# A scan spread more evenly over an expert loop, with a reordered preamble, keys summed in blocks of 32 rows, and a head norm done by halves

## The chip, the cores and the metric

The kernel runs on all 8 cores of one Trainium2 chip, and each core computes one of the 8 sequences of the batch. The metric is the device time of the slowest core, in microseconds (us). Engines are named PE (matmul), DVE (vector), ACT (scalar), POOL (GpSimd) and SP (which only issues DMAs).

## The reference

A token mixer in the style of RWKV with a scan in both directions, an expert layer over the layer-normed input, and then a second layer (two attentions and another expert layer), which the change doesn't touch. Cut to what matters:

```python
xc = conv3(x); dx = xc - x                       # T=512 tokens, D=256
xxx = x + dx * maa_x
m = einsum('btfc,fcd->fbtd', tanh(xxx @ maa_w1), maa_w2)
xw, xk, xv, xr, xg = (x + dx * (maa_f + m[f]) for f in ...)
r, k, v = xr @ Wr, xk @ Wk, xv @ Wv; g = silu(xg @ Wg)
decay = exp(-exp(time_decay + tanh(xw @ decay_w1) @ decay_w2))
# per head (16 heads, K=16 keys, 16 values): S = decay*S + k v^T, forward;
# and the same backward, each without / with its own token; y[v] = sum_k r[k] S[k, v]
y = (y_fwd + y_bwd) * sigmoid(dx @ gate_w + gate_b)
yn = (y - mean_head) / sqrt(var_head + 64e-5) * ln_w + ln_b
mixer = (yn * g) @ Wo
# experts: E=8, hidden 704, the 2 best of 8 for each token, weighed by their raw scores
experts = sum_k score_k * ((silu(x @ W1[e_k]) * (x @ W2[e_k])) @ W3[e_k])
```

## The kernel before

**Preamble.** The input is normed on DVE, turned by PE, and `dx` and `xxx` are made. Matrix products in float32 precision are done with three float16 products each: a high half (ACT copies it into float16) and a low half (`L570` on DVE for the first 128 channels, `L459` on POOL for the second 128). `mixed(i)` on DVE makes the five mixed inputs in the order `MIX = [2, 0, 1, 3, 4]`, from PE's small products `mix` (`L1005`). The `UNITS` (`L964`, 128 output channels each) follow on PE: gate, v, tw, k, decay, r, g. `rank_scores` and `find_slots` on DVE choose the two experts of each token and its row in a scratch list, PE counts the chosen (`L987` to `L992`, in bank 7), and POOL writes the tokens to the list with 8 indirect DMAs (`scatter_tokens`, `L467`). Tile `r` lies over the normed tokens that these DMAs read, so ACT's copy of unit r waits for them. SP stores v and loads it again, repeated over partitions (`load_values`, 8 DMAs of 64 KB for each group, `L369`).

**Expert loop.** `NJ = 15` jobs of 128 tokens with one expert's weights each (1408 KB `up_w`, 768 KB `down_w`, three buffers each), in 30 steps s; step s is half s % 2 of job s // 2. The last 7 jobs have weights chosen at run time, fetched by POOL (`gather_weights`, `L475` and `L479`); SP fetches the others. In each step PE runs `up(s)` (`L1046`), `down` of the job before (`L1072`) and `turn_hidden(s-1)` (`L1057`); ACT takes the silu (`L838`), and DVE multiplies (`product(s)`, `L671`). `up(s)` waits for `product(s-2)`.

**Scan.** It rides in the same loop. There are `NG = 16` groups of 2 values, with 3 pieces each (48 pieces) on DVE:

```python
            for s in range(STEPS):
                piece(2 * s)
                ...
                product(s)
                piece(2 * s + 1)
```

Pieces 0 and 1 of a group are a scan in each direction (`L692`, `L694`), piece 2 adds both (`L699`), forms the next group's outer product (`L681`) and weighs by r (`L705`). Two pieces in each step end the scan in step 23. PE then sums over the 16 keys with two matmuls (`sum_keys`, `L1092`) against a 0/1 matrix 128 wide, all accumulated in bank 7. After both halves of the channels are gated (`gate_y`, `L711`), both are turned by PE, normed together on DVE (steps 26 to 28: `L719` to `L736`), turned back, and go through `mixer_out` (`L1120`) after the last step. Rows of the second layer's weights (`FFN1`, four pieces of 768 KB) are loaded in steps 22 to 25 (the code's `FFN1_STEPS`), split into halves by ACT (`L936`) and POOL (`L510`). `load_consts1` in step 25 loads 1536 KB and 18 smaller tensors.

**End of the layer.** Each job's output is stored (`store_y`), POOL gathers the rows of each token (`gather_outputs`, `L489`, 8 indirect DMAs), and DVE adds them to the residual (`combine`, `L766`).

What sets the order is the code, engine by engine: each engine runs its own list in order, and semaphores do the rest. Names in the profile carry `b_` ahead; `consts` holds r, k, w (the decay) and v, and `ffn` the preamble's weights.

## Time and profile before

| | |
|---|---|
| time, median of 3 runs (lowest to highest) | 416.17 us (414.56 to 417.24) |
| the profiled execution's own time | 417.73 us |
| its span (core 3, the slowest; the others 407.6 to 411.1) | 416.0 us |
| PE busy | 355.1 us (85%) |
| DVE busy | 278.6 us (67%) |
| ACT busy | 154.6 us (37%) |
| POOL busy | 80.2 us (19%) |
| moved by DMA | 60.48 MB |

The span is from the first to the last instruction of the core; the time has 1.7 us more around it. A share of busy time is a mean over stages with different limits, so the rows below are by stage. Matmuls overlap, so the space between two starts tells more than a duration. A float32 matmul appears as two records.

### The profile page before, as it was taken

What the parts mean: (1) busy time and instruction counts of PE and PEld (TensorE: products, weight loads), DVE (VectorE), ACT (ScalarE), POOL (GpSimd) and SP (SyncE); (2) the same over time, 40 slices, a digit from 0 to 9 for tenths busy, and PEclk for the clock granted to TensorE, in tenths of its full rate; (3) what the DMA queues carried; (4) which work ended last, traced back from release to release, by engine and by line L of the source; (5) the groups of instructions that cost most, each with busy time, mean ns of one, the idle gap of its engine ahead of it and who ended that gap; (6) DMA issues with size and microseconds to landing.
All of it is one profiled execution on the core that took longest, in us unless ns stands there. A gap on an engine that the chain in (4) does not pass through costs nothing. (4 is left out here: it accounts for less than half of the span.)

```text
span 416.0 us, 5443 instructions; the slowest of 8 cores (407.6 to 416.0 us)
## 1 busy us (share of the span) xinstructions
PE 355.1 (85%) x1928; PEld 216.3 (52%) x1928; DVE 278.6 (67%) x439; ACT 154.6 (37%) x302; POOL 80.2 (19%) x80
## 2 busy tenths in 40 slices
PE   0885688989999999999869793299999999998996
PEld 0521235655666656666446472145534445867675
DVE  3879755999999999999912433649895334166012
ACT  1352363222212222122423430074386554366751
POOL 3375520000001222122474006330000000030000
PEclk9995699999999999999997897578999999999999
DMA  6995778899998899993499912100000000000001
GB/s 167 249 296 205 176 140 238 234 294 212 275 298 247 250 240 254 337 261 148 154 269 314 321 54 77 36 0 2 0 2 2 2 2 0 2 0 2 2 2 52
DMA packets 22107, 60.48 MB, mean 145 GB/s; under 512 B 6256, under 2 KB 12944, under 8 KB 20032
## 3 DMA queue, kind: packets, MB, share of 16 engines
q1 hardware_dynamic: 18864, 42.09, 36.9%
q0 software_dynamic: 2784, 17.70, 13.9%
q8 instruction: 16, 0.26, 0.3%
q10 hardware_dynamic: 432, 0.34, 0.3%
q14 instruction: 11, 0.09, 0.1%
HBM read 54.08 MB, written 6.03 MB: 144 GB/s over the span
## 5 line engine op out<-in xcount | busy, mean ns | idle before, releaser
L1046 PE MATMUL b_bank<-b_up_w,b_xgT 128*128 128x384 f32 (+2 forms) x300 | 83.2, 426 | 7.2 <-DMA b_up_w<-in_ffn_up,b_weight_row 6.6
L1046 PEld LDWEIGHTS b_bank<-b_up_w,b_xgT 128*128 128x128 f32 x300 | 55.2, 196 | 35.4 <-issue 11.5
L1072 PE MATMUL b_bank<-b_down_w,b_work 128*128 128x256 f32 x180 | 47.9, 394 | 0.3
L838 ACT ACTIVATE b_work<-b_bank 128x384 f32<-128x384 f32 (+1 forms) x30 | 13.9, 463 | 80.6 <-PE b_bank L1046 80.6
L1627 ACT ACTIVATE b_prob<-b_bank 128x384 f32<-128x384 f32 (+1 forms) x72 | 35.4, 542 | 14.5 <-PE b_bank L1809 14.3
L692 DVE TENSOR_TENSOR_SCAN b_fwd<-consts,b_kv 128x512 f32<-128x512 f32 x32 | 38.8, 1213 | 0.0
L694 DVE TENSOR_TENSOR_SCAN b_bwd<-b_kv,consts 128x511 f32<-128x511 f32 x32 | 38.3, 1196 | 0.0
L1072 PEld LDWEIGHTS b_bank<-b_down_w,b_work 128*128 128x128 f32 x180 | 31.2, 192 | 9.4 <-issue 6.3
L1092 PE MATMUL b_bank<-b_fwd,b_key_sum 128*128 128x512 f32 x64 | 30.9, 606 | 6.0 <-DVE b_fwd L705 6.0
L1706 PE MATMUL b_bank<-b_xh,ffn 128*128 128x512 f16 x96 | 31.5, 392 | 0.0
L671 DVE TENSOR_TENSOR b_work<-b_work,b_bank 128x384 f32<-128x384 f32 (+1 forms) x30 | 15.2, 506 | 24.0 <-ACT b_work L838 23.9
L1805 PE MATMUL b_bank<-b_qT,b_kz 96*128 96x192 f16 (+4 forms) x128 | 27.3, 273 | 2.2 <-ACT b_prob L1627 2.0
L964 PE MATMUL b_bank<-b_work 128*128 128x512 f16 x66 | 21.0, 487 | 5.2 <-issue 3.5
L1809 PE MATMUL b_bank<-consts 128*128 128x128 bf16 (+1 forms) x128 | 23.9, 230 | 0.0
L1759 PE MATMUL b_bank<-ffn,b_hid 128*128 128x256 f32 x96 | 22.7, 382 | 0.0
L699 DVE TENSOR_TENSOR b_fwd<-b_fwd,b_bwd 128x1024 f32<-128x1024 f32 x16 | 21.8, 1365 | 0.3
L845 ACT ACTIVATE b_work<-b_bank 128x384 f32<-128x384 f32 x30 | 14.7, 491 | 19.6 <-PE b_bank L1057 18.3
L681 DVE TENSOR_TENSOR b_kv<-consts,b_v_rep 128x1024 f32<-128x1024 f32 x16 | 19.5, 1219 | 3.5 <-ACT b_g L883 3.5
L475 POOL DMA_INDIRECT b_up_w<-in_ffn_up,b_weight_row x7 | 8.6, 1234 | 68.4 <-PE b_bank L1046 67.0
L479 POOL DMA_INDIRECT b_down_w<-in_ffn_down,b_weight_row x7 | 12.4, 1777 | 44.5 <-PE b_bank L1072 43.9
L1805 PEld LDWEIGHTS b_bank<-b_qT,b_kz 96*128 96x128 f16 x128 | 12.3, 97 | 16.4 <-ACT b_prob L1627 11.1
L1821 PE MATMUL b_bank<-b_prob,b_v 128*32 128x64 f32 (+5 forms) x352 | 20.1, 325 | 0.4 <-ACT b_prob L1627 0.2
(254 smaller groups left out, 560.9 us busy)
## 6 DMA issues: line engine op xcount, KB each, us to landing
b_up_w<-in_ffn_up SPq DMA_DIRECT2D x8, 1408.0 KB, 8.9
b_v_rep<-scratch_v SPq DMA_DIRECT2D x128, 64.0 KB
b_down_w<-in_ffn_down SPq DMA_DIRECT2D x8, 768.0 KB, 11.3
b_v_rep<-in_ffn_up SPq DMA_DIRECT2D x4, 768.0 KB, 6.7
scratch_xg<-b_zeros SPq DMA_DIRECT2D x1, 1920.0 KB, 14.5
b_xg<-scratch_xg SPq DMA_DIRECT2D x15, 128.0 KB
scratch_yg<-b_work SPq DMA_DIRECT2D x15, 128.0 KB
ffn<-in_ffn_down SPq DMA_DIRECT2D x1, 1536.0 KB, 19.1
```

What stands on the lines that cost most here:

```text
L692: dve.tensor_tensor_scan(fwd[:, n % 2, j, :], w[:, c, :], kv[:, n % 2, j, :], 0.0, ALU.mult, ALU.add).then_inc(scanned, 1)
L694: dve.tensor_tensor_scan(bwd[:, j, T - 2::-1], kv[:, n % 2, j, T - 1:0:-1], w[:, c, T - 1:0:-1], 0.0, ALU.add, ALU.mult).then_inc(scanned, 1)
L699: dve.tensor_tensor(fwd[:, n % 2], fwd[:, n % 2], bwd[:], ALU.add).then_inc(summed, 1)
L964: ins = pe.matmul(ps, ww, vv, start=first and n == 0, stop=last and n == 2)
L1046: ins = pe.matmul(ps[:, to:to + size], xgT[:, j % 2, c], up_w[:, j % NW, c, first:first + size], start=c == 0, stop=c == C2 - 1)
L1072: ins = pe.matmul(bank[6][:, 0:D], hidT[0:size, j % 2, m], down_w[0:size, j % NW, m], start=m == 0, stop=m == HT0 - 1)
L1092: ins = pe.matmul(bank[7][:], key_sum[:, K - 1 - value:K - 1 - value + P], fwd[:, n % 2, j], start=value == 0, stop=value == K - 1)
L1627: act.activation(prob[i % 2][:, heads[0]:heads[0] + len(heads), 0:width], src, ACT.Exp, scale=0.25).then_inc(s["exp_out"], 1)
L1706: ins = pe.matmul(ps, w, v, start=first and n == 0, stop=last and n == 2)
L1759: ins = pe.matmul(bank[4 + t // 2][:, t % 2 * D:t % 2 * D + D], hid[:, m, cols], down1[:, m], start=n == 0, stop=n == MT1 - 1)
L1805: pe.matmul(ps, kz[0:R6, h, i * P:(i + 1) * P], qT[0:R6, 2 * j + h // 2, start:start + width], start=True, stop=False)
L1809: ins = pe.matmul(ps[:, 0:masked], identb, mask[:, 0:masked], start=False, stop=True)
```

## The change

Eight edits.

1. **Order of the preamble.** PE runs five of the `mix` products between the two gate units, the counts are copied out of bank 7 at once (`keep_counts`), and `find_slots` moves from behind `mixed(0)` to behind `mixed(2)`. The 8 scatters stand in two lots of 4, behind the low halves 2 and 3 instead of behind the low half 0.
2. **Scan ahead.** The first outer product waits for unit decay instead of unit g; 4 pieces run ahead of `product(0)`, the other 44 are spread over 28 steps (1 or 2 in each) instead of 2 in each of 24.
3. **Key sums.** Each of the two matmuls of a group writes 32 rows instead of 128, in two different blocks of rows, each block accumulating over 4 values. The rows of y come out in another order, for which the gate's and v's weights are permuted as they are split.
4. **Head norm by half.** The first 128 channels are turned from step 16 on, one tile a step within `turn_hidden`, and centred in step 20; the second half comes after the last step. One square root on ACT serves both, also after the last step.
5. **Second layer's weights.** Their pieces move to step 27 (two loads) and to steps 28 and 29; their low halves move from POOL to DVE. The 1536 KB tensor is loaded in step 15.
6. `load_consts1` moves to step 28, ahead of the loads of pieces 2 and 3.
7. `mixer_out` and the residual are split by half and by tile.
8. The zero fill of the scratch list takes 4 KB packets from `bwd` instead of 1 KB from `zeros`.

```diff
-        Y_FROM = (PIECES + 1) // 2
-        FFN1_STEPS = [Y_FROM + n for n in (-2, -1, 0, 1)]
+        AHEAD, SCAN_STEPS = 4, 28
+        pieces_upto = [AHEAD + (PIECES - AHEAD) * s // SCAN_STEPS for s in range(SCAN_STEPS + 1)]
+        SUM_STEPS = [step_of(3 * n + 2) + 1 for n in range(NG)]
+        FIRST_HALF = SUM_STEPS[NG // 2 - 1] + 1
+        FFN1_STEPS = [SCAN_STEPS, SCAN_STEPS + 1]
...
@@ SP
-                if s == Y_FROM + 1:
+                if s == step_of(3 * NG - 4) + 1:
+                    load_ffn1(0)
+                    load_ffn1(1)
+                if s == 15:
+                    sp.dma_start(keep["down1"], a["ffn1_down"]).then_inc(consts1_in, 16)
+                if s == SCAN_STEPS:
                     load_consts1()
+                if s in FFN1_STEPS:
+                    load_ffn1(2 + FFN1_STEPS.index(s))
@@ POOL
             for i in range(len(MIX)):
                 low_mixed(i)
-                if i == 0:
-                    scatter_tokens()
-            for s in range(STEPS + 2):
-                j, odd = divmod(s + 3, 2)
-                if odd == 0 and E0 <= j < NJ:
-                    gather_weights(j)
-                if s in FFN1_STEPS:
-                    i = FFN1_STEPS.index(s)
-                    pool.wait_ge(ffn1_h_made, i + 1)
-                    pool.tensor_tensor(FFN1[i][2], stage1[:, i % 2], FFN1[i][1], ALU.subtract).then_inc(ffn1_l_made, 1)
+                if i in (2, 3):
+                    scatter_tokens(i - 2)
+            for j in range(E0, NJ):
+                gather_weights(j)
@@ DVE
-            dve.wait_ge(unit_out, unit_end["g"])
+            dve.wait_ge(unit_out, unit_end["decay"])
             outer(0)
+            for q in range(AHEAD):
+                piece(q)
             for s in range(STEPS):
-                piece(2 * s)
-                if s == 13:
+                some = range(pieces_upto[s], pieces_upto[s + 1]) if s < SCAN_STEPS else ()
+                for q in some[:1]:
+                    piece(q)
+                product(s)
+                for q in some[1:]:
+                    piece(q)
+                if s == FIRST_HALF:
                     gate_y(0)
-                if s == Y_FROM + 1:
+                if s == FIRST_HALF + 6:
+                    center_heads(0)
+                    variance_heads(0)
+                if s == SCAN_STEPS:
                     gate_y(1)
-                product(s)
-                piece(2 * s + 1)
+                    low_ffn1(0)
+            low_ffn1(1)
+            center_heads(1)
+            variance_heads(1)
+            head_factors()
+            for c in range(C2):
+                norm_heads(c)
+            low_ffn1(2)
+            for c in range(C2):
+                gate_heads(c)
+            low_ffn1(3)
             residual()
@@ ACT
+                if s == STEPS - 1:
+                    act.wait_ge(yT_ps, 1)
+                    copy_y_half(1, slice(0, T), bank[7][:])
                 if s >= 3 and s % 2:
                     copy_y((s - 3) // 2)
...
+                if s == STEPS:
+                    act.wait_ge(var_made, 3)
+                    act.activation(gn[:, 2], gn[:, 1], ACT.Sqrt, bias=eps[:, 0:1], scale=1.0 / K).then_inc(yt_out, 1)
+                    high_ffn1(2)
+            for c in range(C2):
+                scale_back(c)
+            high_ffn1(3)
@@ PE
                 for j in range(VQ):
-                    value = q * VQ + j
-                    ins = pe.matmul(bank[7][:], key_sum[:, K - 1 - value:K - 1 - value + P], fwd[:, n % 2, j],
-                                    start=value == 0, stop=value == K - 1)
+                    rows, at = divmod(q + j * (K // VQ), 4)
+                    ins = pe.matmul(bank[7][32 * rows:32 * rows + 32], key_sum[:, KEPT - HC * at:KEPT - HC * at + 32],
+                                    fwd[:, n % 2, j], start=at == 0, stop=at == 3)
```

**PE, preamble, before:** from the last units of the gate to the first products of the loop's inputs. `L987` to `L992` are the counts, `L1005` the `mix` products, `L964` the units.

```order
L964 MATMUL b_bank<-b_work 128x512 x12
L987 MATMUL b_bank<-b_chosen,b_earlier 128x32
L989 MATMUL b_bank<-b_chosen,b_ones 128x24
L989 MATMUL b_bank<-b_chosen,b_ones 128x16
L989 MATMUL b_bank<-b_chosen,b_ones 128x8
L992 MATMUL b_bank<-b_chosen,b_ones 128x8 x4
L1005 MATMUL b_bank<-ffn 128x512 x8
L964 MATMUL b_bank<-b_work 128x512 x30
```

The same place in the changed kernel (`L1017` are the units, `L1058` the `mix` products):

```order
L1017 MATMUL b_bank<-b_work 128x512 x6
L1058 MATMUL b_bank<-ffn 128x512 x5
L1017 MATMUL b_bank<-b_work 128x512 x6
L1040 MATMUL b_bank<-b_chosen,b_earlier 128x32
L1042 MATMUL b_bank<-b_chosen,b_ones 128x24
L1042 MATMUL b_bank<-b_chosen,b_ones 128x16
L1042 MATMUL b_bank<-b_chosen,b_ones 128x8
L1045 MATMUL b_bank<-b_chosen,b_ones 128x8 x4
L1058 MATMUL b_bank<-ffn 128x512 x3
L1017 MATMUL b_bank<-b_work 128x512 x30
```

Five of the eight products have moved ahead of the second gate unit and of the counts.

**DVE, start of the expert loop, before:** `L671` is `product`.

```order
L681 TENSOR_TENSOR b_kv<-consts,b_v_rep 128x1024
L692 SCALAR_TENSOR_TENSOR b_fwd<-consts,b_kv 128x512
L694 SCALAR_TENSOR_TENSOR b_bwd<-b_kv,consts 128x511
L671 TENSOR_TENSOR b_work<-b_work,b_bank 128x384
L692 SCALAR_TENSOR_TENSOR b_fwd<-consts,b_kv 128x512
L694 SCALAR_TENSOR_TENSOR b_bwd<-b_kv,consts 128x511
```

And in the changed kernel, where `L697` is the outer product, `L710` and `L712` the scans, `L717` and `L724` the adding and the weighing, and `L687` is `product`:

```order
L697 TENSOR_TENSOR b_kv<-consts,b_v_rep 128x1024
L710 SCALAR_TENSOR_TENSOR b_fwd<-consts,b_kv 128x512
L712 SCALAR_TENSOR_TENSOR b_bwd<-b_kv,consts 128x511
L710 SCALAR_TENSOR_TENSOR b_fwd<-consts,b_kv 128x512
L712 SCALAR_TENSOR_TENSOR b_bwd<-b_kv,consts 128x511
L717 TENSOR_TENSOR b_fwd<-b_fwd,b_bwd 128x1024
L697 TENSOR_TENSOR b_kv<-consts,b_v_rep 128x1024
L724 TENSOR_TENSOR b_fwd<-b_fwd,consts 128x1024
L710 SCALAR_TENSOR_TENSOR b_fwd<-consts,b_kv 128x512
L712 SCALAR_TENSOR_TENSOR b_bwd<-b_kv,consts 128x511
L710 SCALAR_TENSOR_TENSOR b_fwd<-consts,b_kv 128x512
L712 SCALAR_TENSOR_TENSOR b_bwd<-b_kv,consts 128x511
```

The next row in either is a `product`: before, the first of them stood behind one piece, and now it stands behind five (the four ahead and the first of step 0).

**DVE, end of the expert loop, before:** the norm of all heads and the last two products.

```order
L730 TENSOR_REDUCE b_gn<-b_kv 128x64
L671 TENSOR_TENSOR b_work<-b_work,b_bank 128x384
L734 RECIPROCAL b_gn<-b_gn 128x64
L736 TENSOR_TENSOR b_kv<-b_kv,b_gn 128x1024
L671 TENSOR_TENSOR b_work<-b_work,b_bank 128x320
L742 TENSOR_TENSOR b_kv<-b_kv,b_g 128x512 x2
L748 TENSOR_TENSOR x_tok<-b_bank,x_tok 128x512 x2
```

In the changed kernel (`L730` is now `gate_y(1)`, `L821` the low halves of the second layer's weights, and `L687` the last product):

```order
L730 SCALAR_TENSOR_TENSOR b_y<-b_gate,b_bank 128x512
L821 TENSOR_TENSOR ffn<-b_v_rep,ffn 128x1536
L687 TENSOR_TENSOR b_work<-b_work,b_bank 128x320
L821 TENSOR_TENSOR ffn<-b_v_rep,ffn 128x1536
L738 TENSOR_REDUCE b_gn<-b_xnT 128x32
L740 TENSOR_SCALAR b_gn<-b_gn 128x32
L742 TENSOR_TENSOR b_xnT<-b_xnT,b_gn 128x512
L747 TENSOR_TENSOR b_tw<-b_xnT 128x512
L749 TENSOR_REDUCE b_gn<-b_tw 128x32
L753 RECIPROCAL b_gn<-b_gn 128x64
L757 TENSOR_TENSOR b_xnT<-b_xnT,b_gn 128x512 x2
L821 TENSOR_TENSOR ffn<-b_v_rep,ffn 128x1536
```

The norm of the second half and three of the four low halves now stand behind the last product or just ahead of it.

## Rows read from the trace of the kernel before

**Rows 1.** Busy time by stretch: us, then each engine (instructions), PE's granted clock, DMA share, GB/s

```profile
0.00:67.00 67.00, 42.01 (x139) 17.10 (x139) 43.95 (x83) 26.49 (x45) 28.95 (x40) 0.87 0.80 207
73.00:204.00 131.00, 126.80 (x508) 82.26 (x506) 129.83 (x131) 29.96 (x70) 17.52 (x11) 1.00 0.89 254
204.00:234.00 30.00, 21.32 (x84) 14.24 (x84) 12.02 (x12) 12.20 (x20) 15.97 (x8) 0.89 0.84 254
```

**Rows 2.** Timeline of PE in the preamble: start, us, what, idle before it

```profile
35.90 3.77 PE L1005 MATMUL b_bank<-ffn 32*128 32x512 f32 x6 [5.69 <-DVE b_slot_id L653]
...
47.76 7.00 PE L964 MATMUL b_bank<-b_work 128*128 128x512 f16 x18 [3.48 <-issue]
...
66.96 2.82 PE L1046 MATMUL b_bank<-b_up_w,b_xgT 128*128 128x384 f32 x8 [0.56 <-ACT b_xgT L854]
```

**Rows 3.** Timeline of DVE in the preamble

```profile
32.10 0.28 DVE L622 SCALAR_TENSOR_TENSOR b_fit<-b_rank,b_sc 128x32 f32<-128x32 f32 x2
...
36.79 1.40 DVE L580 SCALAR_TENSOR_TENSOR ffn<-b_bank,b_vecs,ffn 128x512 f32<-128x512 f32 x2
38.11 0.68 DVE L570 TENSOR_TENSOR b_work<-ffn,b_work 128x512 f16<-128x512 f32 x1
```

**Rows 4.** Timeline of POOL in the preamble: first scatter, and what follows the eighth

```profile
36.15 1.21 POOL L467 DMA_INDIRECT scratch_xg<-consts,b_slot_id  x1 [2.08 <-DVE b_slot_id L653]
...
46.46 1.16 POOL L459 TENSOR_TENSOR b_work<-ffn,b_work 128x512 f16<-128x512 f32 x1
```

**Rows 5.** Timeline of SP's issues before the loop

```profile
46.36 11.83 SPq L369 DMA_DIRECT2D b_v_rep<-scratch_v  x24
58.24 1.36 SPq L352 DMA_DIRECT2D b_xg<-scratch_xg  x3
```

**Rows 6.** Timeline of PE: starts of two steps, then of a key sum

```profile
87.27 2.74 PE L1046 MATMUL b_bank<-b_up_w,b_xgT 128*128 128x384 f32 x8
...
96.05 1.88 PE L1092 MATMUL b_bank<-b_fwd,b_key_sum 128*128 128x512 f32 x4
97.77 2.74 PE L1046 MATMUL b_bank<-b_up_w,b_xgT 128*128 128x384 f32 x8
```

**Rows 7.** Groups of DVE instructions, 66 to 210 us: busy, mean ns, idle before

```profile
L692 DVE TENSOR_TENSOR_SCAN b_fwd<-consts,b_kv 128x512 f32<-128x512 f32 x32 | 38.8, 1213 | 0.0
...
L699 DVE TENSOR_TENSOR b_fwd<-b_fwd,b_bwd 128x1024 f32<-128x1024 f32 x16 | 21.8, 1365 | 0.3
...
L671 DVE TENSOR_TENSOR b_work<-b_work,b_bank 128x384 f32<-128x384 f32 x13 | 7.0, 537 | 0.8 <-ACT b_work L838 0.8
```

**Rows 8.** Timeline of PE in the second layer: four products of 32 rows, next start

```profile
306.64 1.06 PE L1821 MATMUL b_bank<-b_prob,b_v 128*32 128x512 f32 x8
307.64 0.34 PE L1805 MATMUL b_bank<-b_qT,b_kz 96*128 96x384 f16 x1
```

**Rows 9.** Timeline of PE at the loop's end and the second layer's start

```profile
233.79 4.54 PE L1046 MATMUL b_bank<-b_up_w,b_xgT 128*128 128x384 f32 x8 [2.91 <-DMA b_up_w<-in_ffn_up,b_weight_row]
...
267.38 2.35 PE L1857 MATMUL b_bank<-ident,b_xn 128*128 128x128 f32 x8 [14.61 <-DVE b_xn L1324]
```

**Rows 10.** Two more stretches, columns as in rows 1

```profile
150.00:170.00 20.00, 19.05 (x78) 12.41 (x77) 19.97 (x21) 4.36 (x11) 7.12 (x4) 1.00 1.01 269
...
230.00:240.00 10.00, 7.09 (x23) 4.29 (x22) 3.85 (x6) 4.29 (x7) 0.00 (x0) 0.83 0.98 320
```

**Rows 11.** DMA issues: KB each, median us from issue to landing

```profile
b_up_w<-in_ffn_up SPq DMA_DIRECT2D x8, 1408.0 KB, 8.9
...
b_up_w<-in_ffn_up,b_weight_row POOLq DMA_INDIRECT x7, 14.2
```

**Rows 12.** Page, costliest groups: the key sums

```profile
L1092 PE MATMUL b_bank<-b_fwd,b_key_sum 128*128 128x512 f32 x64 | 30.9, 606 | 6.0 <-DVE b_fwd L705 6.0
```

**Rows 13.** Timeline of ACT: a high half of the second layer's weights

```profile
223.77 1.48 ACT L936 ACTIVATE ffn<-b_v_rep 128x1536 f16<-128x1536 f32 x1 [8.06 <-DMA b_v_rep<-in_ffn_up]
```

**Rows 14.** Timeline of POOL: the first gather of outputs

```profile
252.01 0.97 POOL L489 DMA_INDIRECT b_fwd<-scratch_yg,b_slot_id  x1 [23.57 <-DMA scratch_yg<-b_work]
```

More of the change, by code:

```diff
@@ L138, in layer_zero, with step_of @@
         PIECES = 3 * NG
-        Y_FROM = (PIECES + 1) // 2
-        FFN1_STEPS = [Y_FROM + n for n in (-2, -1, 0, 1)]
-        assert Y_FROM + 5 < STEPS
+        AHEAD, SCAN_STEPS = 4, 28
+        pieces_upto = [AHEAD + (PIECES - AHEAD) * s // SCAN_STEPS for s in range(SCAN_STEPS + 1)]
+        def step_of(piece):
+            return -1 if piece < AHEAD else next(s for s in range(SCAN_STEPS) if piece < pieces_upto[s + 1])
+        SUM_STEPS = [step_of(3 * n + 2) + 1 for n in range(NG)]
+        FIRST_HALF = SUM_STEPS[NG // 2 - 1] + 1
+        assert SUM_STEPS[NG - 1] == SCAN_STEPS == STEPS - 2
+        FFN1_STEPS = [SCAN_STEPS, SCAN_STEPS + 1]
+        NH = TT * HC
         GATE = 3 * P
@@ L448, in low_weight @@
                 pool.wait_ge(weight_h_made, SPLIT.index(what) + 1)
-                high, low = weight_halves[what]
+                high, low = split_to[what]
                 pool.tensor_tensor(low, weights[what], high, ALU.subtract).then_inc(weight_l_made, 1)
@@ L744, in residual @@
             def residual():
-                dve.wait_ge(wo_ps, TT)
-                for h in range(2):
-                    own.add(dve.tensor_tensor(x_tok[:, 2 * h:2 * h + 2], bank[1 + 2 * h][:].rearrange("p (t n) -> p t n", n=D),
-                                              x_tok[:, 2 * h:2 * h + 2], ALU.add))
+                for t in range(TT):
+                    dve.wait_ge(wo_ps, t + 1)
+                    own.add(dve.tensor_tensor(x_tok[:, t], bank[t][:, 0:D], x_tok[:, t], ALU.add))
@@ L825, in high_weight @@
                 act.wait_ge(weight_in[what], 16)
-                act.activation(weight_halves[what][0], weights[what], ACT.Copy).then_inc(weight_h_made, 1)
+                act.activation(split_to[what][0], weights[what], ACT.Copy).then_inc(weight_h_made, 1)
             def high_mixed(i):
@@ L1113, in turn_yn, with turn_back @@
                 ins.then_inc(yT_ps, 1)
[L1115 to L1117 removed]
+            def turn_back(c):
+                pe.wait_ge(yn_made, c + 1)
                 for t in range(TT):
[L1119 to L1122 removed]
+                    ins = pe.transpose(bank[5 + 2 * c][:, t * P:(t + 1) * P], xnT[:, c, t * P:(t + 1) * P], ident[:])
+                ins.then_inc(yT_ps, 1)
@@ L1124, in _, with mixer_out @@
+            def mixer_out(c):
+                pe.wait_ge(y_gated_made, c + 1)
+                for t in range(TT):
+                    ins = pe.matmul(bank[t][:, 0:D], y[:, c, t * P:(t + 1) * P], wo0[:, c], start=c == 0, stop=c == C2 - 1)
+                    if c == C2 - 1:
+                        ins.then_inc(wo_ps, 1)
             unit(0)
+            pe.wait_ge(mixer_in, 16 * 6)
+            pe.wait_ge(t5_out, 2)
+            mix(MIXED[:5])
             unit(1)
             count_chosen()
-            pe.wait_ge(mixer_in, 16 * 5)
```

215 lines of the change are left out of this document (108 added, 107 removed).

## The prediction

> **What bounds the kernel now.** I read the stretches first, then each engine's timeline at their seams. The second layer (267 to 416 us) isn't touched, so the question is when it starts: its first product on PE is at 267.38 us [rows 9]. Ahead of it lie three parts.
>
> The preamble runs to the first product of the loop, at 66.96 us [rows 2]; PE is busy for 42.01 of these 67 us, at a mean clock of 0.87 [rows 1]. The reader should see one knot in it. PE idles 5.69 us until `find_slots` has read bank 7, and shortly after runs at 1.2 GHz: 18 records of units take 7.00 us, 0.39 each [rows 2]. POOL's 8 scatters fill 36.15 to 46.46, and the low half that the next units need comes right behind them [rows 4].
>
> In the scan's part of the loop, 73 to 204 us, DVE is busy for 129.83 of 131 us, PE for 126.80 [rows 1]: both are nearly full, but DVE is the bound, since PE's idle time ahead of the key sums, 6.0 us, is waiting for DVE [rows 12]. From 204 to 234 us DVE has 12.02 us of work, PE 21.32 and a clock of 0.89 [rows 1], with 2.91 us of waiting for the weights in front of step 28 [rows 9]. The scan ends early, and the steps behind it are held up by something else.
>
> **The change, part by part.** *Preamble (edits 1, 2, 8).* `find_slots` takes 36.79 - 32.10 = 4.7 us of DVE, and the first low half follows at 38.11 [rows 3]. Moved two mixed inputs later, it no longer stands ahead of that half; but `mixed(1)` and the copies on ACT still do, and I place the half at 32.3 instead of 38.1, and unit v at 33.3. The slots then come at about 41 instead of 35.7, so the scatters run in two lots from 41.5 to 46.5 and from 47.7 to 52.8 with one low half (1.16 us [rows 4]) between; the last low half, which unit g needs, can start only at 52.8. So g's products run from 54 to 57, at full clock, ACT's copies end near 59.3, and step 0 starts at 60.3 instead of 66.96: -6.7. SP issues its 24 value loads in 11.83 us [rows 5], now from about 41.2 to 53.0, and then waits for the last scatter's landing (about 55.5) to load tokens; they land by 59, just in time. If PE stays at 1.2 GHz through k, r and g, 18 records cost 7.00 instead of about 4.1, so the gain shrinks to about 4. The reordered preamble adds no other work but a copy of 128x72 and some tiny ones, 0.2 us each.
>
> *Scan ahead.* DVE can start its first outer product near 52 (by the same walk, w is ready at 50.4), where it stood behind unit g, a microsecond ahead of step 0. Outer and four pieces are 1.14 + 3 x 2.25 + 3.41 = 11.3 us (spacing of starts 1.13 per 512-column scan, 1.14 for each 1024-column operation; their means, 1.21 and up [rows 7], hold the overlap). That ends at 63.6, when the first silu is ready. All of it is cover under the preamble. `product(0)` stands behind one more piece, at 65.9, so step 2 starts at 66.7 instead of 72.7: -6.0 carried into the loop.
>
> *The loop, steps 2 to 27.* Two steps without a key sum take 96.05 - 87.27 = 8.78 us of PE, 4.39 a step, and a key sum 97.77 - 96.05 = 1.72 [rows 6]. For the new form I take the nearest row: four matmuls of 32 output rows and 512 columns, in four different blocks, take 307.64 - 306.64 = 1.00 us [rows 8], where one alone, by the 1.72 for two, is 0.86. So matmuls in different blocks run side by side. The two of a key sum lie in different blocks too, hence 1.0 at most instead of 1.72; the other end is 1.72, if the two don't overlap. I take 1.0, as the row is of the same type and length. PE: 26 x 4.39 + 14 x 1.0 + 0.45 for four turns (0.11 each, as in a step's three) = 128.6 us. DVE, from 66.4: a group is 4 scans and 3 wide operations, 7.93 us, 126.9 in all; 13.5 are done by then; the rest, 27 products (0.42 apart), `gate_y` (0.65) and the first half's norm (2.9: four operations of 512 columns at half of 1.14 and a small one, with their waits) make 128.3, up to 194.7. So PE would reach step 28 at 195.3, with DVE at 194.7: nearly equal, and I add 1 us for each waiting on the other in turn. Before, these steps ran from 72.7 to 233.8, 161.1 us.
>
> The Trainium skill, "TensorEngine Tiling (Array Packing)", section Key Properties, says that different tiles can load weights and multiply in parallel, and that changing the tiling mode drains TensorE, which speaks against switching to 32 rows and back 16 times. The trace bears out the first, and has room for the second in its 1.00 us against 0.86. With no drain the 14 key sums would take 12 us, with the measured excess 14.
>
> *DMA.* Two steps need 1408 + 768 KB of weights [rows 11], 1.86 groups of values of 512 KB less three loaded ahead (some 480 KB), and 256 KB of tokens and outputs: 2.98 MB. In 2 x 4.9 us that is 304 GB/s. The trace shows 269 at a share of 1.01, and 320 at 0.98 [rows 10]; so the loop would run at the edge of what DMA has delivered. The gathered weights land after 14.2 us in the median [rows 11], and the loop asks for them 4 steps after the buffer is free, 19.6 us. The 1536 KB in step 15 cost 5 us of DMA besides. In all, 39 MB have to land between 58 and 195 us, 285 GB/s; at 269 it takes 145 us, 8 more. I take 3 us between nothing and 8. The bound below is 0, since DMA can't help. POOL no longer has operations of the second layer's weights between the gathers, so the wait of 2.91 and the 1.2 GHz behind it (4.54 us for a step's half instead of 2.74 [rows 6, 9]) go.
>
> Sum: steps 2 to 27 take 128.6 + 1 + 3 = 132.6 us, -28.5.
>
> *The tail.* Here the change pays back. ACT's copy of the last output stands behind the square root, which waits for DVE's norm of the second half, and behind a high half of 1.48 us [rows 13] whose load waits for consts and for an earlier low half. From the start of step 28: the last product at +8.7, low half 1 and its high half at +12.0, norm +15, root and high half +17, copy +18. Before, step 28 started at 233.79 and the store's gather began at 252.01, 18.2 later [rows 9, 14]; now 18 + 2.9 for the store = +20.9, to +22.5 if the load of the third weight piece is late. Of the rest (gathers, combine, 15.4 us to 267.38) nothing changes, but DVE's residual ends later and `mixer_out` runs at 1.2 GHz; I give it 1 us. In all +4, between +2 and +9. What hides DVE's low halves (1.8 us each) is the gathers' own 10 us.
>
> Sum: -6.0 - 28.5 + 4 = -30.5. The profiled execution took 417.73, so 387.2; it stood 1.56 above the median of the runs, so I forecast **386 us** against 416.17.
>
> **The rivals.**
> *A, the forecast*, with its own spread of the three terms: 380 to 391, chance 0.55.
> *B, key sums don't overlap.* The two matmuls of a key sum, each with a weight load of its own and only two of them, may run one after the other: 14 x 0.72 + 1 = 11 us more, 397. Against it stands the 1.00 us of rows 8. Chance 0.08.
> *C, DMA holds the loop.* At 269 GB/s or less for the whole loop, or with weights landing late after step 15, 5 us more than my 3 and 1.8 of 1.2 GHz behind each of one to three waits: 391 to 400, about 395. For it: shares of 1.01 at 269 [rows 10]. Against it: at a clock of 1.00 and with PE busy for 126.80 of 131 us, the loop before never waited for weights up to 204 us [rows 1], and the 14.2 us of a gather leave 5 of the 19.6. Chance 0.22.
> *D, better than forecast.* No slip by DMA, the tail at +2, slowest core closer to the others: 376 to 380. Chance 0.11.
> *E, slower than before.* The weights of all 7 gathered jobs come late as step 28's did: each costs a wait of 2.91 us and 1.8 of 1.2 GHz behind it [rows 6, 9], 4.7 x 7 = 33 us on top of 386: 419, and it decides from a delivery below 39 MB in 168 us = 232 GB/s. The change asks DMA for more per us, and eight cores ask at once; but 320 GB/s were delivered when asked [rows 10]. Chance 0.03.
> That the change doesn't do what it says is B. A further 0.01 is for 400 to 412 from several of these.
>
> **How the numbers follow.** The forecast is A's. The range takes A, C and most of B and D: 378 to 399, leaving out half of D's chance, E and some of B. A measurement of this kernel can tell about 1%, 4 us. Faster by more than that: A, B, C and D, 0.96. Slower by more: 0.03. Within: 0.01.
>
> **What would show it.** Step 0 should start near 60, with no idle of 5 us ahead of the `mix` products. Key sums should take 1.0 us from start to start (1.7 says B). Steps should be 4.9 us apart with DVE over 95% busy, and step 28 should start near 199; idle time in front of `up` put down to weights says C or E. From step 28 to the second layer should take 37 to 38 us instead of 33.6, with ACT's last output copy behind the root. The forecast is wrong if the preamble's clock stays low to its end, or if SP's queue of consts delays the third weight piece past the norm.

## The result, and the profile after

The changed kernel takes **396.83 us** in the median of 4 runs (395.53 to 397.96) against 416.41 for the kernel before in the same session: a ratio of **0.9551, 95% interval 0.9518 to 0.9585**. The profiled execution took 397.96, with a span of 396.2 on core 4, the slowest (the others 385.1 to 395.2). The forecast was 386, so of 30 us expected some 19.6 came. The forecast's own spread (rival A) was 380 to 391 us; the measured time lies outside it, in the 391 to 400 of rival C. (In the traces of one later run, with two pieces ahead, cores 6 and 7 had a lower clock than the others; of it only cores 0 to 5 are read.)

Where each core stands at four points, as a mean over the 8 cores, in us (the forecast was worked out for the slowest core):

| | step 0 | step 2 | step 28 | layer one's first product | steps 2 to 28 | tail |
|---|---|---|---|---|---|---|
| before | 65.4 | 71.1 | 230.9 | 263.1 | 159.8 | 32.2 |
| after | 62.8 | 70.7 | 205.8 | 244.3 | 135.1 | 38.5 |
| after, core 4 | 65.5 | 72.4 | 210.1 | 248.8 | 137.7 | 38.7 |
| forecast | 60.3 | 66.7 | 199.3 | 236.9 | 132.6 | 37.6 |

The stretches of core 4, with the columns of [rows 1]:

```profile
0.00:65.00 65.00, 40.81 (x138) 16.42 (x138) 53.13 (x93) 26.50 (x45) 29.26 (x39) 0.89 0.82 206
72.00:163.00 91.00, 91.00 (x408) 59.40 (x408) 84.99 (x88) 24.34 (x59) 9.30 (x8) 1.00 1.00 289
163.00:175.00 12.00, 7.95 (x25) 5.08 (x22) 11.83 (x14) 1.61 (x5) 1.33 (x2) 0.75 1.02 328
175.00:210.00 35.00, 35.00 (x154) 22.47 (x152) 28.00 (x30) 8.90 (x21) 8.90 (x5) 0.99 0.66 216
210.00:249.00 39.00, 22.65 (x88) 15.67 (x87) 24.65 (x45) 12.43 (x16) 10.96 (x11) 0.76 0.52 165
```

Up to 163 us PE is busy for all of 91.00 us and DVE for 84.99: the bound has gone from DVE to PE. The third row is new: 12 us in which PE works 7.95, at a clock of 0.75.

**Key sums.** PE's timeline; the two matmuls of a group now take 0.98 us from start to start, 1.72 in [rows 6]:

```profile
76.93 1.05 PE L1152 MATMUL b_bank<-b_fwd,b_key_sum 128*32 128x512 f32 x4
77.91 2.60 PE L1099 MATMUL b_bank<-b_up_w,b_xgT 128*128 128x320 f32 x12
```

**Preamble.** PE's timeline, the counterpart of [rows 2], and the row of ACT that PE waited for:

```profile
51.58 2.76 PE L1017 MATMUL b_bank<-b_work 128*128 128x512 f16 x12 [0.85 <-issue]
58.92 4.86 PE L1017 MATMUL b_bank<-b_work 128*128 128x512 f16 x12 [4.58 <-ACT consts L927]
...
65.48 2.82 PE L1099 MATMUL b_bank<-b_up_w,b_xgT 128*128 128x384 f32 x8 [0.57 <-ACT b_xgT L896]
```

```profile
58.27 1.08 ACT L927 ACTIVATE consts<-b_bank 128x512 f32<-128x512 f32 x2 [4.47 <-DMA scratch_xg<-consts,b_slot_id]
```

The idle of 5.69 us ahead of `mix` is gone, but a new one stands ahead of unit g. Its products (row at 58.92) reuse r's bank, and ACT's copy of r waits until the last scatter has landed, because `xn_tok`, which the scatters read, lies in r. After this idle time the granted clock is 0.56: 12 records take 4.86 us there, against 2.76 in the row at 51.58.

**The stall.** PE's timeline near step 20, then SP's queue before it, then DMA issues in a window of 3 us around these (KB, median us to landing, here of one load):

```profile
163.57 2.85 PE L1099 MATMUL b_bank<-b_up_w,b_xgT 128*128 128x384 f32 x8
...
170.47 0.66 PE L1141 MATMUL b_bank<-ident,b_xg 128*128 128x128 f32 x2 [4.05 <-issue]
...
174.12 3.35 PE L1099 MATMUL b_bank<-b_up_w,b_xgT 128*128 128x320 f32 x12
```

```profile
143.16 0.63 SPq L436 DMA_DIRECT2D ffn<-in_ffn_down  x1
143.83 0.64 SPq L371 DMA_DIRECT2D b_xg<-scratch_xg  x1
```

```profile
b_xg<-scratch_xg SPq DMA_DIRECT2D x1, 128.0 KB, 26.5
```

PE turns the tokens at 170.47. They were asked for at 143.83, right behind the 1536 KB of the second layer's down weights, and landed 26.5 us later, at 170.3. The profile names "issue", but the times meet. Behind the wait PE runs at a granted clock of 0.61 (170.4 to 177.3 us), so `up` takes 3.35 us (174.12) where it takes 2.60 at 77.91. All seven other cores wait for tokens too, 1.57 to 3.33 us at a time: core 2 for this load and for the next one, the others for the next one alone, which landed 24.8 to 26.9 us after its issue on cores 0 to 3.

**The tail.** The last down product on PE, ACT behind it, POOL's first gather and PE's first product of the second layer:

```profile
223.52 1.76 PE L1132 MATMUL b_bank<-b_down_w,b_work 128*128 128x256 f32 x6 [0.58 <-ACT b_work L887]
...
248.80 2.35 PE L1913 MATMUL b_bank<-ident,b_xn 128*128 128x128 f32 x8 [10.58 <-DVE b_xn L1380]
```

```profile
227.18 0.35 ACT L998 ACTIVATE b_gn<-b_gn,b_eps 128x64 f32<-128x64 f32 x1 [2.41 <-DVE b_gn L749]
227.62 1.48 ACT L966 ACTIVATE ffn<-b_v_rep 128x1536 f16<-128x1536 f32 x1
229.01 0.36 ACT L902 ACTIVATE b_work<-b_bank 128x256 f32<-128x256 f32 x1
```

```profile
231.80 1.42 POOL L508 DMA_INDIRECT b_fwd<-scratch_yg,b_slot_id  x1 [30.67 <-DMA scratch_yg<-b_work]
```

As forecast, the last copy of y (229.01) stands behind the root and a high half, 3.7 us after its product's end; the gather comes 21.7 us behind step 28 (forecast 20.9 to 22.5).

### The profile page after: what moved, and what is told of

It is laid out like the page before. It is cut to its first block and busy times, and to the rows that moved or that the text cites. A ratio compares the mean times of both kernels' runs of the same rounds, so it can differ in the third digit from the quotient of the medians.

```text
span 396.2 us, 5474 instructions; the slowest of 8 cores (385.1 to 396.2 us)
## 1 busy us (share of the span) xinstructions
PE 342.8 (87%) x1928; PEld 207.8 (52%) x1928; DVE 284.3 (72%) x453; ACT 152.9 (39%) x303; POOL 68.1 (17%) x75
## 3 DMA queue, kind: packets, MB, share of 16 engines
q1 hardware_dynamic: 17616, 42.09, 38.7%
## 5 line engine op out<-in xcount | busy, mean ns | idle before, releaser
L1099 PE MATMUL b_bank<-b_up_w,b_xgT 128*128 128x384 f32 (+2 forms) x300 | 81.1, 418 | 0.6 <-ACT b_xgT L896 0.6
L1099 PEld LDWEIGHTS b_bank<-b_up_w,b_xgT 128*128 128x128 f32 x300 | 52.8, 192 | 32.0 <-issue 14.0
L1132 PE MATMUL b_bank<-b_down_w,b_work 128*128 128x256 f32 x180 | 49.0, 402 | 1.2 <-ACT b_work L887 1.2
L710 DVE TENSOR_TENSOR_SCAN b_fwd<-consts,b_kv 128x512 f32<-128x512 f32 x32 | 38.8, 1213 | 0.0
L712 DVE TENSOR_TENSOR_SCAN b_bwd<-b_kv,consts 128x511 f32<-128x511 f32 x32 | 38.3, 1196 | 0.0
L1017 PE MATMUL b_bank<-b_work 128*128 128x512 f16 x66 | 21.7, 491 | 11.1 <-ACT consts L927 6.2
L1762 PE MATMUL b_bank<-b_xh,ffn 128*128 128x512 f16 x96 | 30.4, 379 | 0.0
L687 DVE TENSOR_TENSOR b_work<-b_work,b_bank 128x384 f32<-128x384 f32 (+1 forms) x30 | 15.2, 508 | 14.8 <-ACT b_work L880 14.8
L887 ACT ACTIVATE b_work<-b_bank 128x384 f32<-128x384 f32 x30 | 14.7, 490 | 28.1 <-PE b_bank L1110 23.7
L494 POOL DMA_INDIRECT b_up_w<-in_ffn_up,b_weight_row x7 | 9.6, 1374 | 67.8 <-PE b_bank L1099 65.9
L1017 PEld LDWEIGHTS b_bank<-b_work 128*128 128x128 f16 x66 | 7.3, 119 | 26.1 <-issue 15.5
L1877 PE MATMUL b_bank<-b_prob,b_v 128*32 128x64 f32 (+5 forms) x352 | 20.1, 325 | 0.4 <-ACT b_prob L1683 0.2
L498 POOL DMA_INDIRECT b_down_w<-in_ffn_down,b_weight_row x7 | 9.9, 1415 | 58.5 <-PE b_bank L1132 58.5
L717 DVE TENSOR_TENSOR b_fwd<-b_fwd,b_bwd 128x1024 f32<-128x1024 f32 x16 | 19.5, 1220 | 0.2
L1555 DVE RECIPROCAL b_den<-b_bank 128x16 f32<-128x16 f32 x8 | 2.1, 258 | 24.5 <-PE b_bank L1891 24.5
## 6 DMA issues: line engine op xcount, KB each, us to landing
b_up_w<-in_ffn_up SPq DMA_DIRECT2D x8, 1408.0 KB, 11.9
```

The lines of the kernel that those rows point to most:

```text
L710: dve.tensor_tensor_scan(fwd[:, n % 2, j, :], w[:, c, :], kv[:, n % 2, j, :], 0.0, ALU.mult, ALU.add).then_inc(scanned, 1)
L712: dve.tensor_tensor_scan(bwd[:, j, T - 2::-1], kv[:, n % 2, j, T - 1:0:-1], w[:, c, T - 1:0:-1], 0.0, ALU.add, ALU.mult).then_inc(scanned, 1)
L717: dve.tensor_tensor(fwd[:, n % 2], fwd[:, n % 2], bwd[:], ALU.add).then_inc(summed, 1)
L1017: ins = pe.matmul(ps, ww, vv, start=first and n == 0, stop=last and n == 2)
L1099: ins = pe.matmul(ps[:, to:to + size], xgT[:, j % 2, c], up_w[:, j % NW, c, first:first + size], start=c == 0, stop=c == C2 - 1)
L1132: ins = pe.matmul(bank[6][:, 0:D], hidT[0:size, j % 2, m], down_w[0:size, j % NW, m], start=m == 0, stop=m == HT0 - 1)
```

## The experiments

Eleven kernels ran. Ratios are to the kernel before; 0.001 is 0.42 us. Positions are means of the 8 cores, as in the table above.

**1. r's copy freed.**

```diff
-        xn_tok = r.rearrange("p c t -> p (c t)").rearrange("p (t n) -> p t n", n=D)
+        xn_tok = up_w[:, NW - 1].rearrange("p c n -> p (c n)")[:, 0:TT * D].rearrange("p (t n) -> p t n", n=D)
...
-                if what == "r" and c == 0:
-                    act.wait_ge(scattered, 16 * 2 * TT)
```

> The changed kernel, but the scattered tokens are made in a buffer of their own (part of the third gate-and-up weight buffer, which is filled later) and no longer in r, so ScalarE's copy of r doesn't wait for the last scatter to land; nothing else is changed. Theory: in the changed kernel unit g's products waited 4.58 us for that copy, and the copy 4.47 us for the landing of the scatter (core 4), which is most of the 5.2 us by which step 0 came later than forecast. Then the wait ahead of unit g falls below 1 us, unit g starts near 54.5 on core 4 and step 0 at 61 to 62.5 there (65.48 in the changed kernel), and the time falls by 2 to 4 us, to 393 to 395. Rival: the tokens themselves (loaded only when the scatter has landed, issued at 58.2) or the weights arrive no earlier, so step 0 stands where it was, or the scan's first pieces, which don't start earlier than the decay units, pass the 4 us on to step 2: then unit g moves and the time stays within 1 us of 396.8.

Ratio 0.9554 (0.9515 to 0.9593): no change. Step 0 came at 61.1 (62.8), step 2 at 69.5 (70.7), but steps 2 to 28 took 137.0 (135.1). The rival held in its number, and its reason only in part: the scan's pieces hold step 2 on five cores, but step 2 did come 1.2 us earlier, and what the preamble gave, the stall took back (5.39 us on core 4, 4.05 before). The copy's wait is gone, and two others take its place. PE on core 4, then on core 3:

```profile
55.52 4.09 PE L1015 MATMUL b_bank<-b_work 128*128 128x512 f16 x12 [3.44 <-POOL b_work L479]
```

```profile
64.36 1.05 PE L1150 MATMUL b_bank<-b_fwd,b_key_sum 128*32 128x512 f32 x4 [1.64 <-DVE b_fwd L724]
...
69.28 0.55 PE L1108 MATMUL b_bank<-ident,b_work 128*128 128x128 f32 x3 [1.12 <-DVE b_work L687]
```

Unit g then waits for the low half that POOL makes behind its scatters, and on five cores step 2 waits for DVE, which on core 3 has outer product, four pieces and product(0) from 54.97 to 69.2. On the other three (0, 4 and 6) step 2 follows step 0 after PE's own 6.93 us.

**2. The 1536 KB at step 28.**

```diff
-                if s == 15:
-                    sp.dma_start(keep["down1"], a["ffn1_down"]).then_inc(consts1_in, 16)
...
             def load_consts1():
+                sp.dma_start(keep["down1"], a["ffn1_down"]).then_inc(consts1_in, 16)
```

> The changed kernel, but the load of layer one's down weights (1536 KB) is issued by SP at the head of the load of layer one's constants (step 28) and not in step 15; nothing else is changed. Theory: in the changed kernel this load stands in SP's queue ahead of the tokens of the pairs of steps 18 to 22, whose landing takes up to 26.5 us there, and TensorE waits for them near step 20 (4.05 us and, on other cores, 2.6 to 3.3) and runs at 1.2 GHz behind that. Then no wait over 1 us for tokens is left in steps 2 to 28, these steps take 131 to 134 us (137.7), step 28 starts near 204 on core 4, and the time falls by 3 to 6 us, to 391 to 394. Rival: all 16 DMA engines are full in this stretch anyway (share 1.00 to 1.02), so the wait only moves to another transfer (weights of an even step or of a gathered pair) or the load's 1536 KB, now in the tail, are late for layer one: the time stays within 1.5 us of 396.8 or goes above it.

Ratio 0.9509 (0.9477 to 0.9540), 1.7 us less than the change, which the intervals don't separate. The trace does: no wait over 1 us is left in the loop, and steps 2 to 28 take 130.8 us on seven cores and 131.3 on the eighth. The tail takes 42.7 (38.5). ACT and PE in it, core 4:

```profile
224.19 1.48 ACT L965 ACTIVATE ffn<-b_v_rep 128x1536 f16<-128x1536 f32 x1 [5.11 <-DMA b_v_rep<-in_ffn_up]
```

```profile
228.22 5.33 PE L1170 MATMUL b_bank<-b_rwkv_wo,b_y 128*128 128x256 f32 x16 [5.79 <-DVE b_y L761]
```

The third weight piece is now the load that is late in the same queue, and the last copy of y stands behind it on ACT. Theory and rival both held, each in its stretch; the time fell by less than the 3 to 6 us of the theory.

**3. The 1536 KB at step 22.** `if s == 22:` in place of `if s == 15:`, nothing else.

> The changed kernel, but the load of layer one's down weights (1536 KB) is issued in step 22 and not in step 15, behind the last tokens of the loop in SP's queue. Theory: with the load at step 28 the loop's stall near step 20 was gone (steps 2 to 28 took 131 us in place of 137.7), but ScalarE then waited 5.11 us for stage-1 weights in the tail, ahead of the last copy of y, so nearly all was given back. In the changed kernel the DMA engines are only 0.66 busy from 175 to 210 us; a load issued in step 22 (near 172) fits in there: no wait for tokens over 1 us in the loop, steps 2 to 28 in 131 to 133 us, the tail from step 28 to layer one's first matmul in 38 to 39.5 us as in the changed kernel, and the time falls by 4 to 7 us, to 390 to 393. Rival: the values' loads, which stand behind it in the same queue, are then late for VectorE, which waits 2 to 5 us in steps 23 to 27: the time falls by less than 2 us.

Ratio **0.9400 (0.9342 to 0.9458)**, 6.3 us below the change, within the 4 to 7 of the theory. Steps 2 to 28 take 130.8 on all cores (131.1 on one), the tail 39.1. PE never stands still, core 4:

```profile
72.00:163.00 91.00, 91.00 (x405) 58.83 (x404) 87.39 (x90) 24.51 (x60) 9.70 (x8) 1.00 0.99 289
163.00:202.00 39.00, 39.00 (x174) 25.83 (x174) 38.43 (x43) 9.81 (x24) 6.29 (x6) 1.00 0.89 286
```

The same bytes in the same loop, at 289 GB/s up to 163 us as before: it was where the load stands, not the amount, that made the stall. The move changes two things at once, what stands behind the load in SP's queue and the stretch that it falls into (from 142 to 172 us the DMA share is 1.01 here even without it; from 175 to 210 us it was 0.66 in the changed kernel), and no run changes one of them alone. The landings speak for the queue: in the changed kernel, on cores 0 to 3, the 1536 KB landed 17.9 to 21.1 us after their issue and the tokens right behind them 3.8 to 4.4 us later. Here the load of the same tokens took 15.2 us on core 4 instead of 26.5. The weights that POOL gathers in this stretch, in another queue, were later by less (on core 4 18.4 against 14.7 us in the median, 130 to 180 us), and nothing waited for them.

**4. Both key-sum matmuls in one block of rows**, first in the changed kernel, then with the load in step 22.

```diff
-                    rows, at = divmod(q + j * (K // VQ), 4)
+                    rows, at = divmod(q * VQ + j, 4)
```

> The changed kernel, but the two key-sum matmuls of a group write to the same block of 32 rows, one after the other, and not to two different blocks; everything else is as in the changed kernel. The order of the mixer's values within a head is thereby another one than the norm and the output product expect, so the mixer's part of the output is not the reference's; the work and its amount are the same. Theory: it is the block of rows that lets the two run beside each other (start to start 0.98 us for two in the changed kernel, 1.72 before), so a key sum costs 1.7 us of TensorE again: about 16 sums x 0.74 = 12 us of TensorE work, in steps 2 to 28, and the time rises by 7 to 12 us, to 404 to 409. Rival: the loop is held by DMA transfers or VectorE and not by TensorE; then the sums fall into waits that are there anyway, and the time rises by less than 3 us.

> The run with the 1536 KB load in step 22, with the two key-sum matmuls of a group written to the same block of 32 rows (as in the earlier run with one block; the mixer's part of the output is again not the reference's, the work is the same). Theory: in the first pair of runs the longer sums cost only 5.8 us, because the stall by late tokens near step 20, which the changed kernel has, was taken up by the slower loop (steps 2 to 28: 142.7 us against 137.7 with the stall and 131 without it). Without the stall in either, 15 or 16 sums of 0.74 us more should all show: steps 2 to 28 in 142 to 143 us in place of 130.8, the time 11 to 12 us above the run with the load in step 22, 402 to 404. Rival: VectorE, busy for 126.6 of 130.8 us, or DMA takes part of it: less than 8 us.

Ratios 0.9690 (0.9650 to 0.9730) and 0.9710 (0.9645 to 0.9776): 5.8 us above the change, which is less than the 7 to 12 expected, and 12.9 above experiment 3. Steps 2 to 28 take 142.7 us on every core in both. PE, core 4 of the first:

```profile
74.94 1.90 PE L1152 MATMUL b_bank<-b_fwd,b_key_sum 128*32 128x512 f32 x4
76.77 2.60 PE L1099 MATMUL b_bank<-b_up_w,b_xgT 128*128 128x320 f32 x12
```

Two in one block take 1.83 from start to start, in two blocks 0.98: 14 x 0.85 = 11.9, just the 142.7 - 130.8. So the overlap is of the blocks, and it shows in full only once the stall is gone. The slower loop shows no wait for tokens, with the load in either step.

**5. No pieces ahead**: `AHEAD, SCAN_STEPS = 0, 28`, in the changed kernel, then with the load in step 22.

> The changed kernel, but without the four pieces of the scan ahead of VectorE's product(0): all 48 pieces are spread over steps 0 to 27. Theory: the four pieces, about 11 us of VectorE, run while TensorE is still in the preamble; without them the same work falls into the loop, where VectorE is busy for 93 of 100 us already, so products of steps 0 and 1 come earlier (product(0) near 63 to 66) but the loop is 26 or 27 steps of about 4.98 us plus what VectorE then lacks: 28 steps x (48 pieces x 2.75 + product 1.3 x 28) is 168 us of VectorE from step 0 at most, and the time rises by 2 to 8 us, to 399 to 405. Rival: since step 2 stood still at 72.4 (72.7 before the change) with the four pieces ahead of product(0), these hold the loop's start as much as they relieve the loop: then step 2 starts 5 us or more earlier and the time is the same within 1.5 us or lower.

> As the run with the load in step 22, without the four pieces of the scan ahead of product(0), that is, all 48 pieces in steps 0 to 27. Theory: leaving them out cost 8.3 us in the earlier pair of runs because the values' and tokens' loads were then later in SP's queue, behind the 1536 KB (waits of 3 to 14 us near step 20 on some cores and none on others: spans of 391 to 405); VectorE itself has room, since 28 products and 48 pieces take about 145 us of VectorE against 131 for the loop only in part. If that is so, with the load in step 22 the waits are gone and the time is within 2 us of the run with the pieces ahead. Rival: the 11 us of VectorE are what counts: the loop is then bound by VectorE in steps 2 to 27 and the time is 5 to 9 us above the run with the pieces ahead, with VectorE busy to over 98 in 100 and TensorE waiting for its products.

Ratios 0.9750 (0.9697 to 0.9802), 8.3 us above the change, and 0.9495 (0.9435 to 0.9555), 4.0 above experiment 3. Half of the first loss is the stall, grown; core 0 of it, PE:

```profile
179.31 0.66 PE L1141 MATMUL b_bank<-ident,b_xg 128*128 128x128 f32 x2 [14.19 <-issue]
```

The other half remains, between theory (2) and rival (5 to 9), and neither had its cause. In the mean step 2 comes 2.8 us earlier (68.3 against 71.1), the loop takes 134.6 instead of 130.8, and the tail is 0.4 longer, 1.4 us in all; but the cores differ, and the slowest sets the time. On cores 0, 3 and 5 the loop takes 132.9 to 133.2: steps 2 to 28 now hold 15 key sums instead of 14, about 1.2 us of PE, and PE waits 0.6 to 0.8 us for DVE. On cores 1, 2, 6 and 7 it takes 134.7 to 137.6, and there PE waits for tokens again, 1.8 to 3.9 us in all, though the 1536 KB aren't ahead of them. Core 7, the slowest:

```profile
157.19 0.41 PE L1141 MATMUL b_bank<-ident,b_xg 128*128 128x128 f32 x2 [2.68 <-issue]
```

On core 2 such a load landed 20.9 us after its issue. So a large load ahead isn't the only thing that makes tokens late; what does it here stays open. DVE is full as well, here on core 1, where 2.4 of PE's 2.7 us of idle time are waiting for tokens; the second row is of experiment 7 below, with four pieces ahead, core 3:

```profile
69.30:204.60 135.30, 132.59 (x585) 84.89 (x583) 134.32 (x139) 34.71 (x84) 22.43 (x14) 1.00 0.97 281
```

```profile
71.20:202.00 130.80, 130.80 (x581) 84.87 (x579) 126.59 (x132) 34.56 (x83) 16.08 (x14) 1.00 0.96 288
```

**6. Square root behind the last copy of y** (with the load in step 22).

```diff
-                if s == STEPS:
+                if s == STEPS + 1:
                     act.wait_ge(var_made, 3)
                     act.activation(gn[:, 2], gn[:, 1], ACT.Sqrt, bias=eps[:, 0:1], scale=1.0 / K).then_inc(yt_out, 1)
                     high_ffn1(2)
```

> As the run with the load in step 22, and ScalarE does the square root and the third high part of the stage-1 weights behind the last copy of y and no longer ahead of it. Theory: in the changed kernel the last copy of y stood 3.7 us behind the end of its matmuls because ScalarE waited for VectorE's variance first, and GpSimd's gathers of y (231.80) and VectorE's last waits for them (0.75 and 0.59) hang on it. With the copy first the gathers start 2.5 to 3.7 us earlier, the table load moves behind the copy and the square root comes 0 to 0.5 us later; VectorE's chain through the output product (residual at 236.5) isn't shortened, so what is gained is at most the waits of 1.3 us and what the gathers' own pace of 1.25 us each held: 0.5 to 2 us less than the run without this. Rival: the table load and the square root are pushed back by the copy and its wait, the norm and the output product with them: 0.5 to 1 us more.

Ratio 0.9396 (0.9330 to 0.9462), tail 38.3 (39.1 in experiment 3): under what the runs can tell. In the mean of the cores the copy came 15.2 us behind the start of step 28 instead of 20.1, but POOL's first gather only at 21.6 instead of 22.9, less than the 2.5 to 3.7 us expected: the store of the copied tile, asked for earlier, now took 5.9 us until the gather could start, 2.4 before. DVE's residual, the end of the chain over norm and `mixer_out`, starts at 26.6 (27.4); on core 4 it is 26.4 both here and in the changed kernel.

**7. All three edits** (1, 3 and 6), **8.** the key-sum matrix made earlier on DVE, and **9.** two pieces ahead.

> As the run before it (load in step 22, square root behind the last copy of y), and the scattered tokens in a buffer of their own, so that ScalarE's copy of r doesn't wait for the scatter. Theory: freeing the copy moved step 2 by only 1.1 us in the mean of the cores (70.65 to 69.5), since VectorE's four pieces and product(0) come at 69 anyway, and the loop gave it back in the stall (139.9 us on core 4 in place of 137.7), which is now gone: 1 to 1.5 us less than the run without this. Rival: the loop is held by DMA transfers as a whole (share 1.00 from 72 to 163): an earlier start is given back in full, 0 us.

> The run with all three edits, and VectorE makes the key-sum matrix (clearing and cast, about 1.1 us) ahead of its last low half, where it waits 2.00 us for ScalarE anyway, and no longer between this half and its first outer product. Theory: with ScalarE's copy free of the scatter, step 2 is held by VectorE: outer product, four pieces and product(0) in 13.8 us from 55 to 69, and TensorE waited 1.47 and 1.11 us for these. Then the outer product starts 0.9 to 1.2 us earlier, step 2 at 68.3 in the mean of the cores (69.5), steps 2 to 28 stay at 130.8, and the time falls by about 1 us, which only the profile can show. Rival: something else that starts the outer product (values, decay) comes no earlier: step 2 stays at 69.5.

> As the run before it, with two pieces of the scan ahead of product(0) in place of four. Theory: with none ahead step 2 came at 68.3 but the loop took 133 to 137 us, since VectorE was full (134.3 of 135.3), and with four ahead TensorE is full (130.80 of 130.80, VectorE 126.6). Two pieces are 4.5 to 5.7 us of VectorE, about its room of 4.2: step 2 comes 1 to 2 us earlier than with four, the loop takes 131 to 133, and the sum is the same within 1 us. Rival: the waits of the two engines on each other in turn grow as soon as both are full, as with none ahead: 2 to 4 us more.

Ratios 0.9395 (0.9324 to 0.9466), 0.9373 (0.9299 to 0.9446) and 0.9396 (0.9353 to 0.9439): none is told apart from experiment 3. In the traces the second layer begins 1.1 us earlier in experiment 7 than in experiment 6, as the theory had it, but the times don't show it. Step 2 came at 69.5, 70.0 and (six cores) 67.3, the loop took 130.9, 131.0 and 131.4 to 131.8. The second layer begins at 238.4 with all three edits, 239.3 in experiment 8, 238.4 on the six cores of experiment 9, 241.0 in experiment 3. Experiment 8's rival held, for a reason that nobody had named. DVE, then POOL, core 3 of experiment 8:

```profile
52.23 0.17 DVE L813 CAST b_key_sum<-b_key_sum_in 128x8 f32<-128x8 f16 x1
54.11 0.69 DVE L582 TENSOR_TENSOR b_work<-ffn,b_work 128x512 f16<-128x512 f32 x1 [1.72 <-ACT b_work L873]
54.72 2.20 DVE L697 TENSOR_TENSOR b_kv<-consts,b_v_rep 128x1024 f32<-128x1024 f32 x1
```

```profile
54.68 1.15 POOL L479 TENSOR_TENSOR b_work<-ffn,b_work 128x512 f16<-128x512 f32 x1 [2.32 <-ACT b_work L873]
```

In the changed kernel the cast took 1.20 us on core 4 and the outer product 1.21. Now, on six of the eight cores, the cast takes 0.17 and the outer product 2.19 or 2.20: what DVE runs beside POOL's low half is about 1 us longer, and the microsecond only moved. In experiment 9 the second layer begins 0.9 us earlier than in experiment 8: step 2 comes 2.6 us earlier, the loop gives back 0.6 and the tail 1.2.

## Why the prediction was off by 11 us, and where it held

**Held.** The mechanism and its order: the knot ahead of `mix` went, key sums overlap (A, not B: 0.98 against my 1.0), the bound moved to PE, waits for gathered weights went, and the tail gave back (38.7 against 37.6, with the copy behind the root at the place forecast). Of the tail I had named the wait for the copy as its cause; experiment 6 says that this copy alone isn't it, since the residual starts as late without it, and what of the 6.3 us belongs to which step stays open.

**The preamble, forecast -6.0, on the slowest core -0.3 (mean -0.5).** Two steps of the walk failed. "ACT's copies end near 59.3" took g's products to start when the low half is there, and to run at full clock. It left out that they use r's bank, whose copy waits for the scatters' landing, and they then ran at a granted clock of 0.56 (4.86 us for 12 records instead of 2.76). Step 0 was forecast at 60.3 and came at 62.8 in the mean. Without this wait it came at 61.1 in experiment 1; over all traces it is 62.6 to 63.7 with the wait and 60.5 to 61.1 without. (Core 4's 65.48 alone says less: in other runs with the wait it is 61.2 to 64.2.) And "DVE can start its first outer product near 52" came true on some cores only (51.7 to 56.6, 55.23 on core 4), since w came later than by the walk (52.8 on core 4's ACT against 50.4) and a low half and a cast of 1.2 us follow. Of the 4.0 us between the mean of step 2 (70.7) and the forecast 66.7, the copy is 1.2 (69.5 without it). The other 2.8 have two causes in experiment 1: on five cores DVE's late start (its first outer product at 53.1 to 55.5), which an early cast didn't mend, and on three PE's own way from step 0 to step 2, 6.93 us with the key sum that now lies between them, where the forecast left 6.4. Two pieces ahead instead of four brought step 2 to 67.3, near the forecast, and the time didn't move.

**The loop, forecast 132.6, measured 137.7 on core 4, 135.1 in the mean.** The term "DMA, 3 us" was mis-sized: undisturbed the loop takes 130.8, so the stall is 6.9 us on core 4, 4.05 of waiting and the rest mostly the lower clock behind it, and 4.3 in the mean. (In the sum behind this term "1.86 groups of values" should be 0.93, 13 groups over 14 pairs of steps; its 480 KB are right.) Rival C had its size and its step 15, at the wrong object: I priced the bandwidth of 1536 KB (5 us of DMA) and looked for late weights, while those never waited (0.6 us of idle ahead of `up` in the whole kernel, for ACT). What waited were 128 KB of tokens behind it in SP's queue. The shares of 1.01 were no threat either: the loop ran at 0.99 with PE always busy.

**PE's own term, 128.6, measured 130.8.** The 1.00 us of [rows 8] was right for the two matmuls, but the rows on both sides grow too. PE, core 0 of experiment 3, from the turn ahead of a sum to the one behind `up`:

```profile
131.69 0.55 PE L1110 MATMUL b_bank<-ident,b_work 128*128 128x128 f32 x3
132.17 1.05 PE L1152 MATMUL b_bank<-b_fwd,b_key_sum 128*32 128x512 f32 x4
133.15 2.85 PE L1099 MATMUL b_bank<-b_up_w,b_xgT 128*128 128x384 f32 x8
135.83 0.38 PE L1141 MATMUL b_bank<-ident,b_xg 128*128 128x128 f32 x2
```

Behind it `up` takes 2.68 from start to start where before 8 such matmuls took 2.58, and the turn ahead 0.48 instead of 0.38; a pair of steps with one sum is 9.96 apart, and 8.78 + 0.98 is 9.76. That is 0.2 for each of 14 sums, 2.8 in all, with which 128.6 - 0.3 + 2.8 = 131.1. The Trainium skill, "TensorEngine Tiling (Array Packing)", section Key Properties, says that changing the tiling mode drains TensorE; a price of 0.1 us a side fits that, but no run here switches without summing. My 1 us for the two engines waiting on each other wasn't needed; the two errors nearly cancel.

So the sum misses 5.7 us in the preamble, 5.1 in the loop and 1.1 in the tail on the slowest core: 11.9 of span at the start of the second layer. That layer then took 147.4 us instead of 148.6, which leaves the 11 of the time.

**Faster than either kernel** is the change with the load in step 22: a ratio of 0.9400, and with all three edits 0.9395. The first is one number in one line.

## What to carry to other kernels

A large load that nobody needs yet can cost more by what stands behind it in its queue than by its bytes: try it past the last small load with a deadline, where the DMA engines have room, and look again at the tail if it goes there. When a step is moved earlier, walk over the buffers that its inputs and outputs share with transfers under way (here tokens in r's place), since that wait has no line in the profile before. When two engines are both near full, a faster form of one's work shows fully only after the next wait is gone, so an edit's price depends on the others: 5.8 us with the stall, 12.9 without.
